# Table loads, one-hot products and a layer of 64 samples in a recommendation tower: where they are issued and how they are tiled

## Chip, cores and metric

One core of a Trainium2 chip runs the whole program once. The metric is the device time of an execution in microseconds; the median over several executions counts. A profiled execution beside them gives the trace.

## The reference

512 samples have one id in each of 32 tables (1000, 1250 or 12500 rows of 256 floats). The rows picked make `e` of 512 x 32 x 256. Then:

```python
dots = jnp.einsum('bnd,bmd->bnm', e, e)      # 32 x 32 per sample
z = dots[:, iu, ju]                          # the 496 above the diagonal
h = jnp.concatenate([z, dense_ctx], axis=1)  # 512 x 512
h = jnp.maximum(h @ W_top1 + b_top1, 0.0)    # 512 wide
h = jnp.maximum(h @ W_top2 + b_top2, 0.0)    # 256 wide
y = h @ W_top3                               # 512 x 1
```

All of it is in fp32.

## The kernel before

**Units.** The samples are worked in 32 units of 16. A unit has 512 embedding rows, gathered by four indirect DMAs of 128 rows (line 258, GpSimd's queue) into a ring `emb` of RING = 6 units. GpSimd waits with unit u until the transposes of unit u - 6 are done. TensorE transposes each gathered part in two chunks (line 482) into PSUM, VectorE evicts chunk 0 and ScalarE chunk 1 into `embT` (helper at line 203), and 64 small matmuls in four strips of 32 columns make the Gram matrices of the 16 samples (line 499, `gram`). After every fourth unit (SPREADS; two or one at the end) `place_dots` copies the results out of PSUM into `dots` (helper at line 196), 16 copies: ScalarE takes t = 0 and 1, VectorE t = 2 and 3, eight each.

**Picked tables.** For eight tables of 1000 rows the rows of the last 256 samples (units 16 to 31) are not gathered but made on TensorE, so these units have three gathered parts. A table is loaded whole, 1000 rows as 125 partitions x 8 rows x 256 (`load_table`, line 217, SyncE's queue) into one of RAW = 3 buffers `raw`. ScalarE rounds it to its high part (line 281), VectorE subtracts for the low part (line 396) and makes eight one-hot matrices of 125 x 256 from the ids (line 404); `pick(f, c)` (line 516) multiplies the two parts by the one-hots, 16 matmuls for each chunk c. VectorE evicts chunk 0, ScalarE chunk 1 (helper at line 209) into `pickedT`. From unit 16 on VectorE copies the picked columns from there into `embT` (line 386), behind its eviction. The products stand in units 2 to 8 and 10 (PICK_AT), between the transposes: part 0 of the unit, Gram matrix of the unit before, chunk 0 of the product, parts 1 to 3, chunk 1.

**The layers.** `layer1(b)` (line 538), `layer2` (line 577) and `layer3` (line 585) follow in batches of 8, 8, 8, 4, 2 and 2 units: the first three in units 9, 17 and 25, batch 3 (64 samples) in unit 29. For 128 and 64 samples layer 1 has the weights as the stationary operand and the dots as the moving one, 64 instructions. For the last two batches of 32 samples it is turned round (`layer1_strips`, line 550): the dots are stationary, in four strips of 32 columns beside each other, and 256 columns of w1 move; `take_part` evicts the four partial sums, and `gather_strips` (line 564) adds them by a matmul with four stacked identities `ident4`.

**Order.** Each engine's order is written out by hand, in a loop over the units; semaphores count the steps. SyncE's queue: ids, the row numbers of the one-hots, the 256 ids of all eight tables to all partitions (1 MB), the ids of one separate part, a wait for the second gather, the dense inputs, tables 0 to 2, w1 in eight DMAs (line 228), w2, then 128 loads of single rows for unit 30, and among these, after waits on ScalarE and VectorE, tables 3 to 7. ScalarE in a unit with product f: `take_embT`, `split_table(f + 1)`, `take_pick(f)`. VectorE there: `take_embT`, `take_pick(f)`, `split_table(f + 1)`, `one_hots(f + 1)`.

Of the kernel before, what the change touches and what calls it, by code (L numbers as in the profile page):

```python
# [2 lines left out]
FIELDS = 32  # L3
# [5 lines left out]
P = 128  # L9
# [10 lines left out]
RING = 6  # L20
# [8 lines left out]
TABLE_P = PICKED_ROWS // ROWS_EACH  # L29
# [4 lines left out]
PICK_AT = {u: f for f, u in enumerate((2, 3, 4, 5, 6, 7, 8, 10))}  # L34
PICKS_UNTIL = (7, 8, 8, 8, 8, 8)
RAW = 3
# [4 lines left out]
STRIPPED = (4, 5)  # L41
# [18 lines left out]
def build_program(nc, tables, ids, single_ids, picked_ids, slot_rows, picked_tables, dense_t, w1_in, b1_in, w2_in, b2_in, w3_in, y_out):  # L60
# [10 lines left out]
    with ExitStack() as ctx:  # L71
# [29 lines left out]
        ident4 = sbuf("ident4", [P, FIELDS])  # L101
        w1 = sbuf("w1", [P, JO, HIDDEN1])
# [23 lines left out]
        ident4_ready = sem("ident4_ready")  # L126
        rows_ready = sem("rows_ready")
        picked_here = sem("picked_here")
        slot_row_here = sem("slot_row_here")
# [82 lines left out]
        def _(sp):  # L212
            def load_table(f):
                if f >= RAW:
                    sp.wait_ge(high_done, f - RAW + 1)
                    sp.wait_ge(low_done, f - RAW + 1)
                sp.dma_start(raw[0:TABLE_P, f % RAW, :, :], picked_tables[f]).then_inc(raw_here[f % RAW], 16)
# [3 lines left out]
            sp.dma_start(picked_sb[:, :, :], picked_ids.partition_broadcast(P)).then_inc(picked_here, 16)  # L221
# [3 lines left out]
            for f in range(RAW):  # L225
                load_table(f)
# [37 lines left out]
        def _(act):  # L264
# [60 lines left out]
            for u in range(UNITS):  # L325
                take_embT(u)
                if u in PICK_AT:
                    if PICK_AT[u] + 1 < len(PICKED):
                        split_table(PICK_AT[u] + 1)
                    take_pick(PICK_AT[u])  # L330
                if u in (9, 17, 25):
                    clip_h2(u // 8 - 1)
                    take_y(u // 8 - 1)
                if u == 29:
                    clip_h2(3)
                    take_y(3)
# [354 lines left out]
```

## Time and profile before

| what | value |
|---|---|
| median of 3 executions | 253.05 us |
| lowest and highest | 252.98 and 257.58 us |
| the profiled execution, its own time | 255.44 us |
| its span, first to last instruction | 253.6 us |
| mean granted TensorE clock, share of full speed | 0.82 |
| busy: TensorE, VectorE, ScalarE, GpSimd | 170.9, 93.9, 64.7, 115.3 us |
| moved by DMA | 27.14 MB |

Durations are read from the profiled execution, so a sum is made against its 255.44 us. Its time lies 2.4 us above the median, and 1.8 us of it lie outside the span. PE is TensorE, PEld its weight load, DVE VectorE, ACT ScalarE, POOL GpSimd, SP SyncE; a q behind the name is the engine's instruction queue. L203 is line 203 of the kernel. A line of a helper stands for all that call it; the names out<-in tell them apart.

### The profile page before, as it was taken

The numbers are of one execution on the slowest core, as the hardware profiler recorded it, in microseconds if no ns is written. First come the engines' busy times: TensorE is split into PE (matmuls) and PEld (weight loads), VectorE is DVE, ScalarE is ACT, GpSimd is POOL, SyncE is SP. The second block draws the span as 40 slices with busy tenths as digits, with TensorE's granted clock in tenths as the row PEclk, the third lists the DMA queues.
The fourth block names the chain that finished last, engine by engine and source line by source line (L and its number), as shares of the span: only waits on it lengthen the run. The fifth ranks groups of instructions, "written<-read, shape, count | busy, mean of one in ns | idle before, by whom it ended". The sixth has DMA issues, their size and how long they took to land.

```text
span 253.6 us, 7110 instructions
## 1 busy us (share of the span) xinstructions
PE 170.9 (67%) x2984; PEld 154.2 (61%) x2984; DVE 93.9 (37%) x239; ACT 64.7 (26%) x159; POOL 115.3 (45%) x116
## 2 busy tenths in 40 slices
PE   0310296838009679296999576985869974999786
PEld 0200286838009568296988465974659954998575
DVE  1600418275044756386113424036250224002651
ACT  0002314150032240603023423024140224001642
POOL 4777878786101754423057777167775130000000
PEclk9999998867756887977999797998555998555797
DMA  5676676955433544513033333123333020000000
GB/s 188 174 211 207 199 226 185 255 172 193 156 126 125 165 145 136 154 64 86 7 88 82 112 98 111 50 65 107 106 106 106 0 65 3 3 0 0 3 4 0
DMA packets 8867, 27.14 MB, mean 107 GB/s; under 512 B 2714, under 2 KB 2971, under 8 KB 7708
## 3 DMA queue, kind: packets, MB, share of 16 engines
q0 software_dynamic: 5328, 14.56, 20.3%
q1 hardware_dynamic: 3076, 12.14, 14.3%
q8 instruction: 23, 0.38, 0.6%
q10 hardware_dynamic: 432, 0.00, 0.1%
q14 instruction: 8, 0.07, 0.1%
HBM read 26.69 MB, written 0.00 MB: 105 GB/s over the span
## 4 chain that ended last, share of the span: by engine, by line
PE 42%; DMA 23%; SPq 15%; DVE 12%; issue 4%; ACT 3%; POOL 0%; ACTq 0%; DVEq 0%
DMA raw<-in_tables 21%; PE mlp_ps L538 16%; SPq L228 13%; PE gram_ps L499 9%; PE embT_ps L482 6%; DVE dots L196 4%; PE mlp_ps L577 4%; DVE embT L203 3%; PE mlp_ps L516 3%; ACT high L281 2%; DVE embT L386 1%; DVE low L396 1%; DMA emb<-in_tables,rows 1%; SPq L229 1%; PE embT_ps L577 1%
## 5 line engine op out<-in xcount | busy, mean ns | idle before, releaser
L258 POOL DMA_INDIRECT emb<-in_tables,rows x111 | 114.8, 1034 | 89.1 <-PE embT_ps L482 57.7
L516 PE MATMUL mlp_ps<-onehot,high 125*128 125x256 f32 x128 | 41.1, 346 | 29.4 <-DVE onehot L404 29.4
L499 PE MATMUL gram_ps<-embT 128*32 128x32 f32 x2048 | 29.5, 214 | 34.6 <-DVE embT L203 18.0
L482 PE MATMUL embT_ps<-ident,emb 128*128 128x128 f32 x222 | 42.4, 333 | 13.9 <-DMA emb<-in_tables,rows 13.8
L499 PEld LDWEIGHTS gram_ps<-embT 128*32 128x32 f32 x2048 | 25.2, 124 | 43.3 <-DVE embT L203 20.1
L516 PEld LDWEIGHTS mlp_ps<-onehot,high 125*128 125x128 f32 x128 | 30.6, 239 | 30.4 <-DVE low L396 29.9
L538 PE MATMUL mlp_ps<-dots,w 128*128 128x128 f32 (+1 forms) x256 | 41.2, 341 | 2.2 <-ACT pickedT L209 2.2
L538 PEld LDWEIGHTS mlp_ps<-dots,w 128*128 128x128 f32 x256 | 40.5, 255 | 2.5 <-issue 2.3
L482 PEld LDWEIGHTS embT_ps<-ident,emb 128*128 128x128 f32 x222 | 31.4, 171 | 17.0 <-issue 8.5
L203 ACT ACTIVATE embT<-embT_ps 128x512 f32<-128x512 f32 (+1 forms) x32 | 17.4, 544 | 89.7 <-PE embT_ps L482 89.6
L516 PE MATMUL mlp_ps<-onehot,low 125*128 125x256 f32 x128 | 38.5, 326 | 0.0
L203 DVE COPY embT<-embT_ps 128x512 f32<-128x512 f32 (+1 forms) x32 | 19.9, 623 | 45.5 <-PE embT_ps L482 45.2
L396 DVE TENSOR_TENSOR low<-raw,high 125x2048 fp32r<-125x2048 f32 x8 | 18.3, 2293 | 42.8 <-ACT high L281 42.8
L516 PEld LDWEIGHTS mlp_ps<-onehot,low 125*128 125x128 f32 x128 | 30.5, 238 | 0.0
L196 DVE COPY dots<-gram_ps 32x112 f32<-32x112 f32 (+5 forms) x80 | 20.9, 261 | 11.5 <-PE gram_ps L499 10.5
L196 ACT ACTIVATE dots<-gram_ps 32x112 f32<-32x112 f32 (+5 forms) x80 | 19.5, 244 | 12.6 <-PE gram_ps L499 11.8
L281 ACT ACTIVATE high<-raw 125x2048 fp32r<-125x2048 f32 x8 | 15.3, 1908 | 17.6 <-DMA raw<-in_tables 15.0
L404 DVE TENSOR_SCALAR onehot<-picked_sb,slot_row 125x256 fp32r<-125x256 int32 x64 | 19.2, 373 | 0.0
L427 DVE TENSOR_SCALAR h1T<-mlp_ps,b 128x128 f32<-128x128 f32 (+2 forms) x10 | 2.7, 313 | 41.7 <-PE mlp_ps L538 40.9
L577 PE MATMUL mlp_ps<-h1T,w 128*128 128x128 f32 (+2 forms) x80 | 11.5, 305 | 0.0
L577 PEld LDWEIGHTS mlp_ps<-h1T,w 128*128 128x128 f32 x80 | 11.1, 220 | 0.1
L303 ACT ACTIVATE h1T<-mlp_ps,b 128x128 f32<-128x128 f32 (+2 forms) x10 | 2.9, 337 | 29.4 <-PE mlp_ps L538 28.7
(42 smaller groups left out, 47.6 us busy)
## 6 DMA issues: line engine op xcount, KB each, us to landing
raw<-in_tables SPq DMA_DIRECT2D x8, 1000.0 KB
w<-in_w SPq DMA_DIRECT2D x8, 256.0 KB, 19.1
emb_single<-in_tables SPq DMA_DIRECT2D x128, 1.0 KB
emb<-in_tables,rows POOLq DMA_INDIRECT x111, 6.3
picked_sb<-in_picked_ids SPq DMA_DIRECT2D x1, 1024.0 KB, 5.3
w<-in_w SPq DMA_DIRECT2D x1, 512.0 KB
ids_sb<-in_ids SPq DMA_DIRECT2D x1, 68.0 KB, 2.0
dots<-in_dense_t SPq DMA_DIRECT2D x1, 64.0 KB, 1.8
```

What stands on the lines that cost most here:

```text
L196: return copy(dst, src.rearrange("i g j -> i j g"), *args)
L203: return copy(dst, src, *args)
L228: sp.dma_start(w1[:, j, :], w1_in[:, j, :]).then_inc(w1_here, 16)
L258: pool.indirect_dma_start(emb[:, u % RING, g, :], None, tables, bass.IndirectOffsetOnAxis(rows[:, g, u:u + 1], 0),).then_inc(emb_here[u % ...
L281: act.activation(high[0:TABLE_P, f % SPLIT, :, :], raw[0:TABLE_P, f % RAW, :, :], ACT.Copy).then_inc(high_done, 1)
L396: dve.tensor_tensor(low[at, f % SPLIT, :, :], raw[at, f % RAW, :, :], high[at, f % SPLIT, :, :].bitcast(fp32), ALU.subtract).then_inc(low_ ...
L404: dve.tensor_scalar(onehot[0:TABLE_P, s, :], picked_sb[0:TABLE_P, f, :], float(PICKED_ROWS - 1), slot_row[0:TABLE_P, s:s + 1], ALU.min, AL ...
L482: last = pe.transpose(embT_ps[u % 2][c][:, g, :], src[:, P * c:P * (c + 1)], ident[:, :])
L499: last = pe.matmul(gram_ps[k % 2][FIELDS * t:FIELDS * (t + 1), slot, :], e, e, start=(c == 0), stop=(c == CHUNKS - 1))
L516: last = pe.matmul(pick_ps(c), part[0:TABLE_P, f % SPLIT, s, P * c:P * (c + 1)], onehot[0:TABLE_P, s, :], start=(s == 0 and n == 0), stop= ...
L538: last = pe.matmul(h1_ps(b, m), w1[:, j, P * m:P * (m + 1)], dots[:, j, columns(b)], start=(j == 0), stop=(j == JO - 1))
L577: last = pe.matmul(h2_ps(b, m), w2[:, c, P * m:P * (m + 1)], h1T[:, c, 0:n], start=(c == 0), stop=(c == M1 - 1))
```

## The change

A table is loaded as 128 partitions x 8 rows (24 rows of the next table come with it and are never picked), and all that reads it works on 128 partitions. SyncE issues tables 0 to 2; ScalarE issues the others, each right behind the split of a table, into the buffer that the split before freed. The ids for the one-hots come in two DMAs, those of table 0 first, and table 0 is issued ahead of the wait for the gathers. The products move from units 2 to 8 and 10 to units 2, 4, 6, 8, 10, 12, 14 and 15; the low part of the next table is made a unit later than the one-hots. RING is 8. Two parts are transposed ahead of the Gram matrix instead of one. VectorE copies the picked columns ahead of the eviction. `place_dots` is cut in two halves, for four-unit placements the second in the unit after. Layer 1 of batch 3 becomes `layer1_strips` with two strips of 64 columns and two stacked identities `ident2`, its layers 2 and 3 move to unit 30, and the clips of batch 4 move behind the loop.

```diff
-RING = 6
+RING = 8
-PICK_AT = {u: f for f, u in enumerate((2, 3, 4, 5, 6, 7, 8, 10))}
-PICKS_UNTIL = (7, 8, 8, 8, 8, 8)
+PICK_AT = {u: f for f, u in enumerate((2, 4, 6, 8, 10, 12, 14, 15))}
+PICKS_UNTIL = (4, 8, 8, 8, 8, 8)
-STRIPPED = (4, 5)
+STRIPPED = (3, 4, 5)
+PLACE_AT = [[k for k, (first, n) in enumerate(SPREADS) if first + n - 1 == u] for u in range(UNITS)]
+PLACE_REST_AT = [[k for k, (first, n) in enumerate(SPREADS) if first + n - (0 if n == 4 else 1) == u]
+                 for u in range(UNITS)]
...
@@ SyncE
             def load_table(f):
-                if f >= RAW:
-                    sp.wait_ge(high_done, f - RAW + 1)
-                    sp.wait_ge(low_done, f - RAW + 1)
-                sp.dma_start(raw[0:TABLE_P, f % RAW, :, :], picked_tables[f]).then_inc(raw_here[f % RAW], 16)
+                sp.dma_start(raw[:, f % RAW, :, :], picked_tables[f]).then_inc(raw_here[f % RAW], 16)
...
-            sp.dma_start(picked_sb[:, :, :], picked_ids.partition_broadcast(P)).then_inc(picked_here, 16)
+            sp.dma_start(picked_sb[:, 0, :], picked_ids[0, :].partition_broadcast(P)).then_inc(picked_here, 16)
+            load_table(0)
...
+            sp.dma_start(picked_sb[:, 1:, :], picked_ids[1:, :].partition_broadcast(P)).then_inc(picked_rest_here, 16)
-            for f in range(RAW):
+            for f in range(1, RAW):
                 load_table(f)
...
             for i in range(0, SINGLE_ROWS, AT_ONCE):
-                if i // AT_ONCE + RAW < len(PICKED):
-                    load_table(i // AT_ONCE + RAW)
@@ ScalarE, split_table(f)
-                act.activation(high[0:TABLE_P, f % SPLIT, :, :], raw[0:TABLE_P, f % RAW, :, :],
+                act.activation(high[:, f % SPLIT, :, :], raw[:, f % RAW, :, :],
                                ACT.Copy).then_inc(high_done, 1)
+                if 1 <= f <= len(PICKED) - RAW:
+                    act.wait_ge(high_done, f)
+                    act.wait_ge(low_done, f)
+                    act.dma_start(raw[:, (f - 1) % RAW, :, :],
+                                  picked_tables[f - 1 + RAW]).then_inc(raw_here[(f - 1) % RAW], 16)
...
-            def place_dots(k):
+            def place_dots(k, t):
                 first, n = SPREADS[k]
                 act.wait_ge(gram_done, first + n)
-                for t in (0, 1):
-                    for q in range(STRIPS):
-                        last = spread(act.activation, k, t, q, ACT.Copy)
-                last.then_inc(dots_act, 1)
+                for q in range(STRIPS):
+                    last = spread(act.activation, k, t, q, ACT.Copy)
+                if t == 1:
+                    last.then_inc(dots_act, 1)
...
@@ ScalarE, the loop
+                if u == 29:
+                    take_part(3)
                 take_embT(u)
                 if u in PICK_AT:
-                    if PICK_AT[u] + 1 < len(PICKED):
-                        split_table(PICK_AT[u] + 1)
                     take_pick(PICK_AT[u])
+                if u == 30:
+                    clip_h2(3)
+                    take_y(3)
+                for k in PLACE_AT[u]:
+                    place_dots(k, 0)
+                if u in PICK_AT and PICK_AT[u] + 1 < len(PICKED):
+                    split_table(PICK_AT[u] + 1)
...
+                for k in PLACE_REST_AT[u]:
+                    place_dots(k, 1)
@@ VectorE, take_embT(u)
-                dve.wait_ge(transposed, u + 1)
...
-                last = evict(dve.tensor_copy, u, 0)
                 if u >= PICKED_UNIT:
+                    dve.wait_ge(pick_dve, len(PICKED))
+                    dve.wait_ge(pick_act, len(PICKED))
...
+                    dve.tensor_copy(embT[:, u % HELD, :, :, FIELDS - len(PICKED):],
+                                    pickedT[:, :, at:at + UNIT, :])
+                dve.wait_ge(transposed, u + 1)
+                evict(dve.tensor_copy, u, 0).then_inc(embT_dve, 1)
@@ VectorE, the loop
+                if u == 29:
+                    take_part(3)
                 take_embT(u)
                 if u in PICK_AT:
                     take_pick(PICK_AT[u])
-                    if PICK_AT[u] + 1 < len(PICKED):
+                if u == 30:
+                    clip_h2(3)
+                for k in PLACE_AT[u]:
+                    place_dots(k, 2)
+                if u in PICK_AT and PICK_AT[u] + 1 < len(PICKED):
+                    one_hots(PICK_AT[u] + 1)
+                    if u + 1 in PICK_AT:
                         split_table(PICK_AT[u] + 1)
-                        one_hots(PICK_AT[u] + 1)
+                if u - 1 in PICK_AT and u not in PICK_AT and PICK_AT[u - 1] + 1 < len(PICKED):
+                    split_table(PICK_AT[u - 1] + 1)
...
+                for k in PLACE_REST_AT[u]:
+                    place_dots(k, 3)
...
-                if u == 28:
+                if u == 29:
                     clip_h1(3)
                 if u == 30:
                     take_part(4)
-                    clip_h1(4)
+            clip_h1(4)
@@ TensorE, layer1_strips(b)
+                n = UNIT * BATCHES[b][1]
+                strips = P // n
                 for h in range(2):
-                    for j in range(0, JO, STRIPS):
-                        for t in range(STRIPS):
-                            last = pe.matmul(part_ps(b, h)[FIELDS * t:FIELDS * (t + 1), :],
+                    for j in range(0, JO, strips):
+                        for t in range(strips):
+                            last = pe.matmul(part_ps(b, h)[n * t:n * (t + 1), :],
...
@@ TensorE, the loop
             for u in range(1, UNITS - 1):
-                transposes(u, (0,))
+                transposes(u, (0, 1))
                 gram(u - 1)
...
                 if u == 29:
-                    layer1(3)
-                transposes(u, range(1, gathered_parts(u)))
+                    layer1_strips(3)
+                if u == 30:
+                    layer2(3)
+                transposes(u, range(2, gathered_parts(u)))
...
                 if u == 29:
-                    layer2(3)
+                    gather_strips(3)
+                if u == 30:
                     layer3(3)
...
             gram(u - 1)
+            transposes(u, (1,))
             layer1_strips(4)
-            transposes(u, (1,))
+            transposes(u, (2,))
             gather_strips(4)
-            transposes(u, (2,))
             gram(u)
```

## Rows read from the trace of the kernel before

**Rows 1.** The page, part 4: the chain that ended last, shares by line.
```profile
DMA raw<-in_tables 21%; PE mlp_ps L538 16%; SPq L228 13%; PE gram_ps L499 9%; PE embT_ps L482 6%; DVE dots L196 4%; PE mlp_ps L577 4%; DVE embT L203 3%; PE mlp_ps L516 3%; ACT high L281 2%; DVE embT L386 1%; DVE low L396 1%; DMA emb<-in_tables,rows 1%; SPq L229 1%; PE embT_ps L577 1%
```

**Rows 2.** Waits: who for whom, us in total, times, longest us.
```profile
ACT L281 <- DMA raw<-in_tables: 23.7, 1, 23.7
...
ACT high L281 <- DMA raw<-in_tables: 15.0, 3, 10.9
```

**Rows 3.** Windows: stretch, us, busy of each engine, PEclk, DMA share, GB/s.
```profile
66.00:80.00 14.00, 3.92 (x18) 3.96 (x19) 4.40 (x9) 2.44 (x2) 0.00 (x0) 0.52 0.33 129
4.00:6.00 2.00, 0.00 (x0) 0.00 (x0) 0.00 (x0) 0.00 (x0) 1.42 (x2) 1.00 1.00 393
```

**Rows 4.** Timeline of SyncE: start us, us, engine line op, count.
```profile
8.00 1.12 SPq L217 DMA_DIRECT2D raw<-in_tables  x3
9.17 34.23 SPq L228 DMA_DIRECT2D w<-in_w  x8
...
45.98 2.12 SPq L217 DMA_DIRECT2D raw<-in_tables  x1
```

**Rows 5.** The chain in order of time: start us, us, what.
```profile
45.98 25.36 DMA raw<-in_tables
...
85.68 28.92 DMA raw<-in_tables
```

**Rows 6.** Timeline of VectorE around the product of unit 5.
```profile
80.82 0.69 DVE L203 COPY embT<-embT_ps 128x512 f32<-128x512 f32 x1 [3.05 <-PE embT_ps L482]
...
83.32 2.29 DVE L396 TENSOR_TENSOR low<-raw,high 125x2048 fp32r<-125x2048 f32 x1 [1.24 <-ACT high L281]
85.53 2.53 DVE L404 TENSOR_SCALAR onehot<-picked_sb,slot_row 125x256 fp32r<-125x256 int32 x8
90.50 0.69 DVE L203 COPY embT<-embT_ps 128x512 f32<-128x512 f32 x1 [2.45 <-PE embT_ps L482]
```

**Rows 7.** The chain in order of time: product halves, slow and fast.
```profile
76.08 3.75 PE mlp_ps L516 x16
...
133.40 1.92 PE mlp_ps L516 x16
```

**Rows 8.** Timeline of VectorE, evictions of plain units, dots and picked columns.
```profile
144.96 0.69 DVE L203 COPY embT<-embT_ps 128x512 f32<-128x512 f32 x1 [2.89 <-PE embT_ps L482]
147.31 0.69 DVE L203 COPY embT<-embT_ps 128x512 f32<-128x512 f32 x1 [1.66 <-PE embT_ps L482]
...
173.48 2.39 DVE L196 COPY dots<-gram_ps 32x112 f32<-32x112 f32 x8 [0.89 <-PE gram_ps L499]
175.90 0.56 DVE L203 COPY embT<-embT_ps 128x384 f32<-128x384 f32 x1
176.38 0.28 DVE L386 COPY embT<-pickedT 128x256 f32<-128x256 f32 x1
```

**Rows 9.** Timeline of TensorE from 154 us: layer 1 of batches 1 to 4.
```profile
156.16 8.66 PE L538 MATMUL mlp_ps<-dots,w 128*128 128x128 f32 x64
...
191.64 9.65 PE L538 MATMUL mlp_ps<-dots,w 128*128 128x128 f32 x64
...
215.09 13.92 PE L538 MATMUL mlp_ps<-dots,w 128*128 128x64 f32 x64
...
239.06 1.93 PE L550 MATMUL mlp_ps<-w,dots 128*32 128x256 f32 x32
```

**Rows 10.** Timeline of GpSimd: one gather and the gap before it.
```profile
6.03 0.95 POOL L258 DMA_INDIRECT emb<-in_tables,rows  x1 [0.30 <-issue]
```

**Rows 11.** The page, part 6, DMA issues: median us to landing last.
```profile
emb<-in_tables,rows POOLq DMA_INDIRECT x111, 6.3
```

**Rows 12.** Windows, ten microseconds each, columns as in rows 3.
```profile
200.00:210.00 10.00, 8.37 (x228) 6.88 (x227) 3.14 (x9) 2.16 (x6) 2.84 (x3) 1.00 0.15 41
...
220.00:230.00 10.00, 10.00 (x50) 10.00 (x49) 0.58 (x3) 0.62 (x3) 0.00 (x0) 0.50 0.00 0
```

More of the change, by code:

```diff
@@ L333, in _ @@
                     take_y(u // 8 - 1)
-                if u == 29:
-                    clip_h2(3)
-                    take_y(3)
-                for k, (first, n) in enumerate(SPREADS):
-                    if first + n - 1 == u:
-                        place_dots(k)
+                for k in PLACE_REST_AT[u]:
+                    place_dots(k, 1)
                 if u in (8, 16, 24):
                     clip_h1(u // 8 - 1)
-                if u == 28:
+                if u == 29:
                     clip_h1(3)
@@ L373, in _ @@
                 at = slice(FIELDS * t, FIELDS * (t + 1))
-                last = dve.tensor_copy(ident4[at, :], ident[at, at])
-            last.then_inc(ident4_ready, 1)
+                dve.tensor_copy(ident4[at, :], ident[at, at])
+            for t in range(2):
+                at = slice(P // 2 * t, P // 2 * (t + 1))
+                last = dve.tensor_copy(ident2[at, :], ident[at, at])
+            last.then_inc(stacks_ready, 1)
             dve.wait_ge(b1_here, 16)
@@ L410, in take_pick, with place_dots @@
                 evict_pick(dve.tensor_copy, f, 0).then_inc(pick_dve, 1)
-            def place_dots(k):
+            def place_dots(k, t):
                 first, n = SPREADS[k]
                 dve.wait_ge(gram_done, first + n)
-                for t in (2, 3):
-                    for q in range(STRIPS):
-                        last = spread(dve.tensor_copy, k, t, q)
-                last.then_inc(dots_dve, 1)
+                for q in range(STRIPS):
+                    last = spread(dve.tensor_copy, k, t, q)
+                if t == 3:
+                    last.then_inc(dots_dve, 1)
             def take_part(b):
@@ L515, in pick @@
                     for n, part in enumerate((high, low)):
-                        last = pe.matmul(pick_ps(c), part[0:TABLE_P, f % SPLIT, s, P * c:P * (c + 1)],
-                                         onehot[0:TABLE_P, s, :],
+                        last = pe.matmul(pick_ps(c), part[:, f % SPLIT, s, P * c:P * (c + 1)],
+                                         onehot[:, s, :],
                                          start=(s == 0 and n == 0), stop=(s == ROWS_EACH - 1 and n == 1))
@@ L563, in gather_strips @@
                         pe.wait_ge(part_dve, done)
-                    last = pe.matmul(h1_ps(b, m), part_sb[:, P * m:P * (m + 1)], ident4[:, :],
+                    last = pe.matmul(h1_ps(b, m), part_sb[:, P * m:P * (m + 1)], stack[:, :],
                                      start=True, stop=True)
@@ L640 @@
     assert all(tables[f].shape[0] == PICKED_ROWS for f in PICKED)
-    picked_ids = a["ids"][PICKED_FROM:, PICKED].T.reshape(-1)
+    picked_ids = a["ids"][PICKED_FROM:, PICKED].T
     ids = ids_in.reshape(UNITS, UNIT, PARTS, JO).transpose(1, 3, 2, 0).reshape(P, PARTS, UNITS)
@@ L666 @@
     arrays = {
-        "tables": np.concatenate([tables[f] for f in ORDER], axis=0),
+        "tables": np.concatenate([tables[f] for f in ORDER + ORDER[:1]], axis=0),
         "ids": np.concatenate([ids.reshape(P, -1), last_row, first_row], axis=1).astype(ids_in.dtype),
```

35 lines of the change are left out of this document (14 added, 21 removed).

## The prediction

> **What bounds the kernel now.** I read the chain of waits first: the table loads hold 21% of it and SyncE's issues of w1 (line 228) another 13% [rows 1], a third of the span, more than any one line of TensorE. The waits by engine say where: ScalarE stood 23.7 us before the first table and 15.0 us before three later ones [rows 2]. The windows say why. From 66 to 80 us the gathers pause and tables are nearly all that moves: the DMA engines are busy for 0.33 of their time at 129 GB/s, about five of sixteen; at 4 to 6 us, when the list of ids goes to 128 partitions, the share is 1.00 at 393 GB/s [rows 3]. The tables are the transfers over 125 partitions. Behind the first three stand the eight w1 issues, 34.23 us, and only then the fourth table, at 45.98 us [rows 4]; it lands 25.36 us later, the last 28.92 us after its issue [rows 5].
>
> TensorE is fed by a serial ring on VectorE: evict the transposes, evict the product, low part, one-hots [rows 6]. A product has two halves of 16 matmuls, 3.75 us at the slow clock and 1.92 at the fast one [rows 7]; with a gap before each, one half falls in each level: 3.75 + 1.92 + 0.7 of transposes = 6.4 us. From 156.2 us on the loop is transposes, eviction, Gram matrix, and every fourth unit TensorE waits for 2.39 us of placing dots [rows 8, 9].
>
> **The change part by part; the loads.** A table now goes to 128 partitions. The cost of its landing is not in the trace: from below 1.05 MB at 393 GB/s, 2.7 us [rows 3], from above the 28.9 us of now [rows 5]. I take 3 to 8, nearest to the row over 128 partitions. The Trainium skill, "DMA: Bandwidth & Descriptors", section on why a DMA increments its semaphore by 16, says that the engines used are the largest number up to 16 that divides both outer sizes: 5 for 125, 16 for 128. The 0.33 agrees for 125, no table over 128 is in this trace, and by the rule alone rival (c) below could not happen. Table 3 is issued by ScalarE after it has split table 1, three microseconds after product 0 ends, and is needed two products later, some 25 us: the spread products hide even the old 25 us. So the two edits cover each other, and what is late next is not a load but VectorE's ring.
>
> The issue on ScalarE: five, at 0.37 us each as SyncE's into an empty queue (1.12 for three); a full one took 4.3 us (34.23/8) [rows 4]. Its two waits are already met (that low part preceded the last product). Behind it in ScalarE's queue stand half of the dots and the next eviction, which the Gram matrix and so TensorE need. VectorE is busy for 0.69 + 2.29 us there, which hides about 1.1 us of it: 0 at 0.37, 5 x 3.2 = 16 us if full. I take 0.37, since one or two tables at most are in that queue. SyncE loses the loads from among its 128 row loads; these end earlier and are wanted at unit 30.
>
> Start: ids of table 0 alone, then table 0, then at about 8 us the other ids and tables 1 and 2. Product 0 stands in unit 2, whose twelfth gather is issued at 3.4 + 11 x 1.25 = 17.1 us (0.95 and 0.30 each [rows 10]) and lands 6.3 us later, the median [rows 11], at 23.4. High, low and one-hots of table 0 and two more copies of ident are done before 16 us, hidden. Product 0 ends at about 28.6 us. If the tables, now on all engines, delay gathers, this moves by at most the 4 us of one more wait; GpSimd needs 16 x 5 = 80 us for the first sixteen units, well ahead of what follows. The ring of 8 costs nothing and gains nothing here.
>
> **The products spread out.** From the end of a product to the end of the next, by rows 6 to 8: one-hots 2.53, eviction of the unit between 0.69, low 2.29, product 6.4 = 11.9 us for two units. Now a product with its unit takes 9.6 (embT evictions at 80.82 and 90.50 us [rows 6]) and a plain unit 2.35 (144.96 to 147.31 [rows 8]): 12.0. Spreading them is worth nothing by itself. The placing is halved: the first half (1.2 us) comes before the low part, after a Gram matrix (0.8) and ScalarE's eviction (0.35 later): 14.3 us; the second half after the next one-hots: 13.1. Layer 1 of the first batch comes between: 2.53 + 1.2, then 9.0 of matmuls (between the 8.66 and 9.65 of [rows 9]), clip, eviction, low and clip 3.9, 1.6 of TensorE, product 6.4: 24.7. The last two stand in units 14 and 15: 2.53 + 2.29 + 6.4 = 11.2. So product ends at 28.6, 42.9, 56.0, 70.3, 95.0, 109.3, 122.4 and 133.6 us. Then transposes 0.6, Gram 0.8, dots 1.2, the copy 0.28, eviction 0.56, Gram 1.1: layer 1 of batch 1 starts at 138.1 us, where it now starts at 156.2 [rows 9]. Saved: 18.1 us.
>
> **Units 16 to 31.** Two transposes instead of one stand ahead of the Gram matrix and the copy of the picked columns (0.28 [rows 8]) ahead of the eviction, so both lie beside other work: a unit falls from 2.3 us to 1.8 at the fast clock (eviction 0.56, Gram 0.76, two transposes 0.35, 0.1 of semaphores), and to 2.35 at the slow one. Without that cover they cost 0.35 and 0.28 us a unit as now. The Gram matrix now stands behind a second gathered part, so a late gather would hold it too; GpSimd is units ahead here (3 x 1.25 us a unit, and the layers give it 12 us each time). The copy's new wait for the last products is met by then. A placement holds TensorE for 1.2 instead of 2.39 us, its second half lies mostly beside the next Gram matrix. Stretch by stretch: 168.0 to 191.6 us (two placements) now 23.7, then 16.4 fast, 18.4 with half of it slow, which I take: 5.3 saved. Layers 1 to 3 of batch 2: 0.5. 204.4 to 215.1: 2.2.
>
> Layer 1 of 64 samples: now 13.92 us at a clock of 0.50 [rows 9, 12]. Instead 32 matmuls of 256 columns, two beside each other. Four beside each other took 1.93 for 32 [rows 9]; two are not in the trace: 1.9 from below, 7.6 from above if they don't overlap, each doubled at the slow clock. I take 3.8, and 5.8 with the first part slow, as the 9.65 us layer 1 that began slow [rows 9]. Added: the eviction of the parts (0.2 of it seen), the gathering 1.05, 0.5 of clips behind the dots on VectorE; layer 2 moves behind the Gram matrix of unit 29 and waits for these dots (1.9, which TensorE waits for now too). In all 17 us from 215.1, for 24.0 now: 7 saved. 
>
> **Sum.** 18.1 + 5.3 + 0.5 + 2.2 + 7 + 0.6 = 33.7 us. The profiled execution took 255.44 us (span 253.6), so 221.7; it was 2.4 us above the median of the runs, 253.05, so on that scale 219 us.
>
> **Rivals.** (a) The clock stays up. Smaller gaps speak for it (1.2 us of dots instead of 2.39), the gaps of 3 us before each product against. Products at 4.5 instead of 6.4 in about six places, 11 us; the halves taken as slow above, 5: 203 us. (b) The clock stays down in the second half, as from 214 to 236 us (0.50 in 220 to 230 though TensorE was busy throughout, 1.00 in 200 to 210 [rows 12]), and small waits that a sum forgets: 2 more in the units, 6 in batch 3, 3 for strips that overlap less: 230 us. (c) The loads stay as slow as now, because it was not the 125 partitions: table 0 costs some 2 us, table 3 up to 4: 225 us, little, by the cover above. (d) Slower: ScalarE is held at each issue until the queue has drained, as SyncE was. Three tables and w1 held it for 34.23 us, some 11.4 us a table [rows 4]. Beyond the 1.1 us hidden that is 5 x 10.3 = 52 us, 271 us. It decides from 34/5 + 1.1 = 8 us an issue; against it is that SyncE's first three went out in 1.12 us, and that there is one table at a time here.
>
> **How the numbers follow.** Forecast 0.60 (211 to 227 us), (a) 0.13, (b) 0.16, (c) 0.05 (the share of 0.33 against 1.00 speaks against it [rows 3]), (d) 0.06. The range 205 to 233 holds the forecast, (b), (c) and a part of (a). A measurement of this kernel tells about 2% from no change. Below 248 lie all but (d), 0.94; of (d)'s 0.06 half falls to issues of 7 to 9 us, which end within 2%: faster 0.94, same 0.03, slower 0.03.
>
> **What would show it.** Right: a DMA share near 1 while tables 0 to 2 land; no wait of ScalarE for a table after the first; product ends some 12 to 14 us apart, with VectorE's low part as the releaser; layer 1 of batch 1 near 138 us; units of about 1.8 us after it; strips of batch 3 in 4 to 6 us. Wrong: issues on ScalarE's queue of microseconds each, TensorE waiting for gathers in units 2 to 15, a product that starts on a table's landing, or layer 1 of batch 1 later than 150 us.

## The result and the profile after

The changed kernel took 231.94 us, the median of four runs (228.86 to 233.33), beside 253.01 for the kernel before on the same chip; the ratio is 0.91, 95% interval 0.8986 to 0.9213. That is 21 us where 34 were forecast. The profiled execution was the fastest one, 228.86 us with a span of 227.1, 3.1 us under its median. Executions more than 1.5% above the fastest of their kernel count in the medians but not in the ratios, so the two can differ.

The chain of waits, shares of the span by line (the page, part 4); it answers to [rows 1]:
```profile
PE mlp_ps L535 17%; PE mlp_ps L557 11%; POOL emb L260 8%; PE gram_ps L518 7%; DVE low L409 7%; PE embT_ps L501 7%; DVE onehot L418 7%; DVE dots L201 6%; PE mlp_ps L599 4%; DVE embT L208 3%; PE mlp_ps L571 3%; DMA emb<-in_tables,rows 3%; PE embT_ps L571 2%; ACT dots L201 1%; DMA ids_sb<-in_ids 1%
```
The tables and w1's issues, a third of the chain of before, have left it. VectorE's low part (line 409, 1% before) and one-hots (line 418, not in the list before) now hold 7% each. GpSimd's gathers are new with 8%, all of it in the first 33 us.

The waits (who for whom, us in total, times, longest), for [rows 2]:
```profile
PE mlp_ps L535 <- DVE low L409: 17.4, 6, 3.8
PE embT_ps L501 <- DMA emb<-in_tables,rows: 16.1, 8, 10.2
ACT L283 <- DMA raw<-in_tables: 9.9, 1, 9.9
```
ScalarE waits for the first table alone, 9.9 us instead of 23.7, and for no later one. (Part of that is the earlier issue of table 0: with the width alone, experiment 1, this wait is 13.2 us.) The median landings (the page, part 6, last number), the timeline of SyncE for [rows 4] and a window of ten microseconds for [rows 3] say why:
```profile
raw<-in_tables ACTq DMA_DIRECT2D x5, 1024.0 KB, 5.7
raw<-in_tables SPq DMA_DIRECT2D x3, 1024.0 KB, 7.9
```
```profile
11.30 0.91 SPq L219 DMA_DIRECT2D raw<-in_tables  x2
12.25 6.02 SPq L232 DMA_DIRECT2D w<-in_w  x8
```
```profile
12.00:22.00 10.00, 4.03 (x75) 2.31 (x73) 4.57 (x7) 2.17 (x3) 7.86 (x8) 1.00 0.98 383
```
A table lands in 5.7 us where [rows 5] had 25.36 and 28.92; while tables 1 and 2 and the weights move, the DMA share is 0.98 at 383 GB/s, and the eight issues of w1 behind them hold SyncE for 6.02 us instead of 34.23. The Trainium skill, "DMA: Bandwidth & Descriptors", section on why a DMA increments its semaphore by 16, gives 16 engines for 128 partitions; the 0.98 agrees, as the 0.33 of before did for 125.

The ring on VectorE (its timeline; in brackets the idle time before) around the product of unit 10, for [rows 6]:
```profile
96.71 2.55 DVE L418 TENSOR_SCALAR onehot<-picked_sb,slot_row 128x256 fp32r<-128x256 int32 x8 [0.68 <-PE mlp_ps L535]
99.18 0.68 DVE L208 COPY embT<-embT_ps 128x512 f32<-128x512 f32 x1
100.93 1.18 DVE L201 COPY dots<-gram_ps 32x112 f32<-32x112 f32 x4 [1.07 <-PE gram_ps L518]
102.12 2.29 DVE L409 TENSOR_TENSOR low<-raw,high 128x2048 fp32r<-128x2048 f32 x1
109.00 0.69 DVE L208 COPY embT<-embT_ps 128x512 f32<-128x512 f32 x1 [4.58 <-PE embT_ps L501]
```
One-hots, eviction, a Gram matrix, dots, low part, and only then the product: each stands behind the one before, and after the low part VectorE idles 4.58 us while TensorE works.

TensorE's timeline, layer 1 of batches 1 and 3 to 5, for [rows 9]:
```profile
140.20 8.57 PE L557 MATMUL mlp_ps<-dots,w 128*128 128x128 f32 x64 [0.28 <-DVE dots L201]
...
191.71 4.72 PE L571 MATMUL mlp_ps<-w,dots 128*64 128x256 f32 x32
208.84 2.94 PE L571 MATMUL mlp_ps<-w,dots 128*32 128x256 f32 x32
217.82 3.56 PE L571 MATMUL embT_ps<-w,dots 128*32 128x256 f32 x32
```
Layer 1 of batch 1 starts at 140.2 us (156.2 before), that of 64 samples on two strips takes 4.72 us (13.92), and the four strips, 1.93 at 239.06 us [rows 9], take 2.94 and 3.56. The chain in order of time shows this end:
```profile
191.36 0.31 DVE dots L201
191.71 4.72 PE mlp_ps L571 x32
196.43 0.37 PE embT_ps L501 x2
...
200.61 0.53 ACT h1T L310 x2
201.19 3.68 PE mlp_ps L599 x16
...
213.01 0.78 PE gram_ps L518 x50
215.40 0.47 ACT h1T L310 x2
215.92 1.97 PE mlp_ps L599 x16
```
The strips start with the last dot and the transposes follow at once. Then TensorE stops for a clip (line 310) at 200.6 us and again at 215.4: layer 2 waits 2.41 and 2.15 us. From 191 to 226 us the granted clock is 0.74:
```profile
191.00:226.00 35.00, 28.47 (x430) 20.35 (x418) 10.80 (x45) 10.24 (x44) 0.00 (x0) 0.74 0.01 2
```

### The profile page after: what moved, and what is told of

It is laid out like the page before. It is cut to its first block, busy times and chain, and to the rows that moved or that the text cites. A ratio compares the mean times of both kernels' runs of the same rounds, so it can differ in the third digit from the quotient of the medians.

```text
span 227.1 us, 7074 instructions
## 1 busy us (share of the span) xinstructions
PE 164.1 (72%) x2960; PEld 142.2 (63%) x2960; DVE 95.4 (42%) x242; ACT 64.7 (28%) x160; POOL 117.0 (52%) x116
## 3 DMA queue, kind: packets, MB, share of 16 engines
q0 software_dynamic: 5328, 14.56, 20.9%
## 4 chain that ended last, share of the span: by engine, by line
PE 55%; DVE 24%; POOL 8%; issue 6%; DMA 4%; ACT 2%; DVEq 0%; ACTq 0%
PE mlp_ps L535 17%; PE mlp_ps L557 11%; POOL emb L260 8%; PE gram_ps L518 7%; DVE low L409 7%; PE embT_ps L501 7%; DVE onehot L418 7%; DVE dots L201 6%; PE mlp_ps L599 4%; DVE embT L208 3%; PE mlp_ps L571 3%; DMA emb<-in_tables,rows 3%; PE embT_ps L571 2%; ACT dots L201 1%; DMA ids_sb<-in_ids 1%
## 5 line engine op out<-in xcount | busy, mean ns | idle before, releaser
L535 PE MATMUL mlp_ps<-onehot,high 128*128 128x256 f32 x128 | 43.4, 360 | 17.4 <-DVE low L409 17.4
L535 PEld LDWEIGHTS mlp_ps<-onehot,high 128*128 128x128 f32 x128 | 32.8, 256 | 18.2 <-DVE low L409 18.1
L208 ACT ACTIVATE embT<-embT_ps 128x512 f32<-128x512 f32 (+1 forms) x32 | 17.4, 543 | 86.7 <-PE embT_ps L501 86.7
L535 PE MATMUL mlp_ps<-onehot,low 128*128 128x256 f32 x128 | 41.0, 341 | 0.0
L518 PEld LDWEIGHTS gram_ps<-embT 128*32 128x32 f32 x2048 | 25.1, 122 | 25.0 <-DVE embT L208 18.8
L535 PEld LDWEIGHTS mlp_ps<-onehot,low 128*128 128x128 f32 x128 | 32.6, 255 | 0.0
L201 DVE COPY dots<-gram_ps 32x112 f32<-32x112 f32 (+5 forms) x80 | 20.9, 261 | 16.8 <-PE gram_ps L518 15.7
L557 PE MATMUL mlp_ps<-dots,w 128*128 128x128 f32 x192 | 25.0, 297 | 3.6 <-DVE dots L201 3.6
L557 PEld LDWEIGHTS mlp_ps<-dots,w 128*128 128x128 f32 x192 | 24.5, 212 | 3.9 <-issue 3.1
L418 DVE TENSOR_SCALAR onehot<-picked_sb,slot_row 128x256 fp32r<-128x256 int32 x64 | 20.3, 388 | 5.8 <-PE mlp_ps L535 5.8
L409 DVE TENSOR_TENSOR low<-raw,high 128x2048 fp32r<-128x2048 f32 x8 | 18.3, 2287 | 0.2
L283 ACT ACTIVATE high<-raw 128x2048 fp32r<-128x2048 f32 x8 | 15.5, 1932 | 0.0
L214 ACT ACTIVATE pickedT<-mlp_ps 128x256 f32<-128x256 f32 x8 | 5.2, 649 | 11.5 <-PE mlp_ps L535 11.5
```

What stands on the lines that cost most here:

```text
L201: return copy(dst, src.rearrange("i g j -> i j g"), *args)
L208: return copy(dst, src, *args)
L283: act.activation(high[:, f % SPLIT, :, :], raw[:, f % RAW, :, :], ACT.Copy).then_inc(high_done, 1)
L409: dve.tensor_tensor(low[:, f % SPLIT, :, :], raw[:, f % RAW, :, :], high[:, f % SPLIT, :, :].bitcast(fp32), ALU.subtract).then_inc(low_don ...
L418: dve.tensor_scalar(onehot[:, s, :], picked_sb[:, f, :], float(PICKED_ROWS - 1), slot_row[:, s:s + 1], ALU.min, ALU.is_equal).then_inc(one ...
L518: last = pe.matmul(gram_ps[k % 2][FIELDS * t:FIELDS * (t + 1), slot, :], e, e, start=(c == 0), stop=(c == CHUNKS - 1))
```

## The experiments

Medians of the runs, with the ratio to the kernel before beside it and its interval. The kernel before measured 252.85, 251.62 and 252.34 us beside the three groups, each on a chip of its own: experiments 1 to 4, 6 to 9, and 5 with 10 to 12. RING = 8 and the ids in two DMAs were not taken out by themselves. The table has one profiled execution each, in us: the starts of layer 1 of batches 1 and 3, and the span.

| kernel | median | batch 1 | batch 3 | span |
|---|---|---|---|---|
| before | 253.0 | 156.2 | 215.1 | 253.6 |
| changed | 231.9 | 140.2 | 191.7 | 227.1 |
| 1 width alone | 222.8 | 122.0 | 180.2 | 220.4 |
| 2 narrow tables | 251.5 | 161.3 | 213.2 | 248.3 |
| 3 clips ahead | 220.6 | 140.0 | 191.5 | 216.6 |
| 4 products dense | 221.8 | 129.0 | 185.3 | 221.4 |
| 5 narrow, w1 first | 245.5 | 152.2 | 206.2 | 239.2 |
| 6 low parts and clips ahead | 201.2 | 119.8 | 174.7 | 199.9 |
| 7 products dense, clips ahead | 210.0 | 127.6 | 181.9 | 208.2 |
| 8 copy late, clips ahead | 219.6 | 138.5 | 191.2 | 215.7 |
| 9 no strips in batch 3, clips ahead | 230.1 | 140.1 | 195.0 | 229.1 |
| 10 as 6, tables by SyncE | 200.4 | 122.2 | 176.1 | 201.8 |
| 11 as 6, dots in one unit | 202.0 | 113.8 | 172.3 | 197.7 |
| 12 as 6, copy late | 198.7 | 119.0 | 171.4 | 196.0 |

**1. The width alone**, in the kernel before.
```diff
-TABLE_P = PICKED_ROWS // ROWS_EACH
+TABLE_P = P
...
-first_row + PICKED_ROWS * (n + 1), :]
+first_row + PICKED_ROWS * n + P * ROWS_EACH, :]
```

> The kernel before with one edit: tables go to 128 partitions; queue, order and units of the products stay. Theory (the 125 partitions made the loads slow, and the loads were a third of the chain): ScalarE's waits for tables fall from 23.7 + 15.0 us to about 10 in all, and the low part and the product of unit 5 no longer start on a landing, so some 25 to 30 us go: 222 to 230 us, as much as the whole change. Rival 1 (SyncE's order, w1 ahead of table 3, was the cause, not the width): 245 to 253 us. Rival 2 (gathers bound it next, with a ring of 6 and all loads on all engines): 235 to 245 us, with TensorE waiting for gathers.

Measured: 222.81 us, ratio 0.8955 [0.8811, 0.9098]. The one edit brings 30 us by the medians and 26 by the ratio. Its four runs (222.2 to 224.6 us) all lie under the fastest of the changed kernel (228.9), so the rest of the change costs time, 9 us by the medians. SyncE's eight issues of w1 take 5.78 us here, with the old order. VectorE's timeline of it shows the dense ring at work:
```profile
54.70 0.65 DVE L209 COPY pickedT<-mlp_ps 128x256 f32<-128x256 f32 x1
56.59 2.30 DVE L396 TENSOR_TENSOR low<-raw,high 128x2048 fp32r<-128x2048 f32 x1 [1.24 <-ACT high L281]
58.81 2.51 DVE L404 TENSOR_SCALAR onehot<-picked_sb,slot_row 128x256 fp32r<-128x256 int32 x8
63.77 0.69 DVE L203 COPY embT<-embT_ps 128x512 f32<-128x512 f32 x1 [2.45 <-PE embT_ps L482]
64.37 0.66 DVE L209 COPY pickedT<-mlp_ps 128x256 f32<-128x256 f32 x1
```
64.37 - 54.70 = 9.7 us for a unit with its product, and 2.45 us of idle time on VectorE before an eviction: a placement of dots (2.39 [rows 8]) fits in there. The unit that has one takes 83.64 - 73.95 = 9.7 us as well.

**2. The change with tables over 125 partitions.** All slices of tables, high and low parts and one-hots end at partition 125.
```diff
+TABLE_P = PICKED_ROWS // ROWS_EACH
...
-sp.dma_start(raw[:, f % RAW, :, :], ...)
+sp.dma_start(raw[0:TABLE_P, f % RAW, :, :], ...)
```

> The changed kernel with tables over 125 partitions again, all else as changed. Theory (the spread products hide even slow loads, about 25 us between two tables): at most 2 to 6 us above the changed kernel, 230 to 238 us, the rise in table 0 and in gathers that meet tables for longer. Rival (the width is the gain): 245 us or more, ScalarE waiting 10 us and more for tables after the first.

Measured: 251.49 us, ratio 1.0112 [0.9945, 1.028]: without the width the change is worth nothing. SyncE's timeline, then TensorE's:
```profile
13.61 32.69 SPq L233 DMA_DIRECT2D w<-in_w  x8
```
```profile
97.64 9.67 PE L558 MATMUL mlp_ps<-dots,w 128*128 128x128 f32 x64 [16.27 <-DMA w<-in_w]
```
Tables 3 to 7 are hidden by the spread products, as the prediction said. The theory that the two edits cover each other has fallen all the same: table 0 is some 9 us later (ScalarE waits 18.9 us for it), table 2 is 4.0 us late, and layer 1 of batch 0 waits 16.27 us for w1, issued behind two slow tables. That layer starts 20.0 us later than in the change (97.6 for 77.6 us); product 3, the last ahead of it, ends 6.8 us later (80.0 for 73.2), so w1 is the larger part.

**3. The clips of batches 3 and 4 ahead of the dots**, on both engines.
```diff
                 take_embT(u)
+                if u == 29:
+                    clip_h1(3)
+                if u == 31:
+                    clip_h1(4)
...
-                if u == 29:
-                    clip_h1(3)
...
-            clip_h1(4)
             clip_h2(4)
```

> The changed kernel with the clips of layer 1 of batches 3 and 4 ahead of the placing of dots on ScalarE and VectorE, instead of behind it. Theory (the tail is longer than forecast since layer 2 of these batches waits for clips that stand behind eight copies of dots, 2.4 and 2.15 us, and the clock falls in these gaps): both waits go, and 5 to 8 us with them, 222 to 226 us where the changed kernel has 229 to 232. Rival (the dots are needed before the next layer 1 anyway, the wait only moves): within 2 us.

Measured: 220.57 us, ratio 0.8855 [0.8745, 0.8965], 11 us under the change, more than expected. Up to layer 1 of batch 3 the two executions agree within 0.5 us. The chain of it in order of time, and the last 25 us as a window:
```profile
191.51 4.71 PE mlp_ps L573 x32
...
197.87 0.69 PE gram_ps L520 x50
198.56 1.93 PE mlp_ps L601 x16
...
203.32 1.86 PE mlp_ps L573 x32
...
207.16 1.90 PE mlp_ps L601 x16
209.06 1.86 PE embT_ps L573 x32
```
```profile
191.00:216.00 25.00, 22.57 (x414) 17.07 (x404) 10.71 (x44) 9.96 (x43) 0.00 (x0) 0.91 0.01 3
```
Layer 2 follows the Gram matrix at once. From the strips of batch 3 to the end it is 25.1 us instead of 35.4. The two waits were 4.6 us together; the other 5.7 go with the clock: 0.91 instead of 0.74, strips of 1.93 us instead of 2.94 and 3.56, layer 2 of 1.93 instead of 3.68.

**4. The products back in units 2 to 8 and 10**, with the order of before on VectorE and ScalarE around them.
```diff
-PICK_AT = {u: f for f, u in enumerate((2, 4, 6, 8, 10, 12, 14, 15))}
+PICK_AT = {u: f for f, u in enumerate((2, 3, 4, 5, 6, 7, 8, 10))}
...
                     take_pick(PICK_AT[u])
+                    if PICK_AT[u] + 1 < len(PICKED):
+                        split_table(PICK_AT[u] + 1)
+                        one_hots(PICK_AT[u] + 1)
...
```

> The changed kernel with the products in units 2 to 8 and 10 again and the order of split, eviction and one-hots of before; loads over 128 partitions, ScalarE's issues and all else as changed. Theory of the prediction (spreading is worth nothing by itself: 9.6 us for a unit with product and 2.35 for a plain one against 12 to 13 for the two): within 4 us of the changed kernel. Rival 1 (early products overlap low part with the second half of the product, and the halved dots no longer stand ahead of the low part): 4 to 10 us faster. Rival 2 (the gathers of units 9 to 15 come too late when these units follow at 2.4 us each): 5 us or more slower.

Measured: 221.75 us, ratio 0.8797 [0.8587, 0.9008], 10 us under the change. Spreading, as it was done, costs 10 us.

**5. Narrow tables, with w1 and w2 ahead of tables 1 and 2 in SyncE's queue** (experiment 2, and this):
```diff
-            for f in range(1, RAW):
-                load_table(f)
             for j in range(JO):
                 sp.dma_start(w1[:, j, :], w1_in[:, j, :]).then_inc(w1_here, 16)
             sp.dma_start(w2[:, :, :], w2_in).then_inc(w2_here, 16)
+            for f in range(1, RAW):
+                load_table(f)
```

> The changed kernel with its tables over 125 partitions (251.5 us), and with layer 1's and layer 2's weights issued ahead of tables 1 and 2 in SyncE's queue instead of behind them. Theory (what the narrow loads cost is the weights behind them in SyncE's queue): the eight issues of w1 take under 15 us instead of 32.7, layer 1 of batch 0 no longer waits 16.3 us for them and starts by 85 us (97.6 without the exchange), and the time falls by 8 to 15 us, to 236 to 244. Rival 1 (w1 is slow by itself or beside the gathers, whatever stands ahead of it): its issues keep 25 us or more, tables 1 and 2 start behind them and come later, and the time is 250 or more. Rival 2 (table 1, now later, holds the second product): w1 is quick, but product 1 ends after 55 us (before the exchange 47), and the time stays within 248 to 255.

Measured: 245.52 us (241.0 to 249.21), ratio 0.9763 [0.9643, 0.9882], so 6 us under experiment 2 by the medians (some 9 by the ratios and by the spans), just above the theory's band. SyncE's timeline and ScalarE's:
```profile
13.22 4.24 SPq L231 DMA_DIRECT2D w<-in_w  x8
```
```profile
44.45 1.91 ACT L284 ACTIVATE high<-raw 125x2048 fp32r<-125x2048 f32 x1 [8.55 <-DMA raw<-in_tables]
```
The theory is right for the queue: 4.24 us for the same eight issues, no wait for w1. The second rival is right beside it: table 1 is now 8.55 us late, its product ends at 58.1 us instead of 49.8 (not the 47 of the expectation), and layer 1 of batch 0 starts at 91.6 us, not by 85. With narrow tables the exchange only chooses who waits.

**6. Clips ahead, and the split of table f in unit 2f - 1**, so that its low part stands beside the product before.
```diff
+SPLIT_AT = {2 * f - 1: f for f in range(1, len(PICKED))}
...
                     one_hots(PICK_AT[u] + 1)
-                    if u + 1 in PICK_AT:
-                        split_table(PICK_AT[u] + 1)
-                if u - 1 in PICK_AT and u not in PICK_AT and PICK_AT[u - 1] + 1 < len(PICKED):
-                    split_table(PICK_AT[u - 1] + 1)
                 if u in (9, 17, 25):
                     clip_h2(u // 8 - 1)
+                if u in SPLIT_AT:
+                    split_table(SPLIT_AT[u])
```

> The kernel with the clips ahead of the dots, and besides each table is split one product earlier: high and low part of table f in unit 2f - 1, so that the low part stands beside the product before and no longer between the one-hots and their product. Theory (after the loads, VectorE's ring one-hots, dots, eviction, low part, product sets the distance of products, 13 to 15 us): a distance of 10.5 to 12 us, seven of them, 14 to 20 us less than the 220.6 of the kernel with the clips alone: 200 to 207 us. Rival (gathers at 10 us for two units, or TensorE itself, are next and near): 212 to 220 us.

Measured: 201.18 us, ratio 0.7983 [0.7915, 0.805], 19 us under experiment 3. VectorE's timeline, and two halves of products from the chain:
```profile
95.57 2.29 DVE L411 TENSOR_TENSOR low<-raw,high 128x2048 fp32r<-128x2048 f32 x1 [1.94 <-ACT high L284]
```
```profile
94.66 1.93 PE mlp_ps L536 x16
...
104.50 2.11 PE mlp_ps L536 x16
```
The low part now starts beside a half of the product before (94.66 us), no longer behind it. TensorE's wait for it, 17.4 us in the change, is gone, and the half that came after that wait took 3.78 us in the change (at 104.47 us) and takes 2.11 here. From the end of the first product to that of the last it is 84.7 us instead of 105.3 (the last ends at 114.8 us, in the change at 135.1).

**7. Experiments 3 and 4 together.**

> Products in the old units and order, and the clips ahead of the dots, both at once. Theory (the two losses lie in different stretches, before and after layer 1 of batch 1, and add): 221.7 less 11 is 209 to 213 us. Rival (the gathers, with units 9 to 31 following fast, hold the second half instead): 215 us or more, with TensorE or ScalarE waiting on gathers.

Measured: 209.99 us, ratio 0.8346 [0.8292, 0.84]; the two add up. With the low part on the ring, spread products lose 10.6 us to dense ones (experiment 3); with it off the ring they beat these dense ones, which still have it on theirs, by 8.8 (experiment 6). Dense products with the low part moved were not run, so which order is the better then stays open. Layer 1 of batch 0 shows one more cost, of the halved dots:
```profile
90.47 9.27 PE L556 MATMUL mlp_ps<-dots,w 128*128 128x128 f32 x64 [5.77 <-DVE dots L201]
```
In experiment 1, with the dots in one piece, it starts at 85.0 us without such a wait and takes 7.38.

**8. On experiment 3, the copy of the picked columns behind the eviction again, and one transposed part ahead of the Gram matrix.**
```diff
-                transposes(u, (0, 1))
+                transposes(u, (0,))
...
```

> The kernel with the clips ahead, but the copy of the picked columns behind the eviction again and one transposed part ahead of the Gram matrix instead of two. Theory of the prediction (0.5 us a unit at the fast clock in 14 plain units of the second half, 0.3 in the units before): 5 to 9 us more than 220.6, 226 to 230 us, units of 2.3 us instead of 1.8. Rival (the clock: longer units stay fast or not by chance): within 3 us.

Measured: 219.62 us, ratio 0.8653 [0.857, 0.8736]: no difference that can be told, as the rival had it. Units of 2.3 us took the place of 1.8 us ones, but the windows of experiment 3 and of this one, in that order, show the clock giving it back:
```profile
140.00:191.00 51.00, 42.83 (x997) 37.51 (x1001) 17.84 (x53) 14.84 (x46) 19.40 (x21) 0.90 0.20 59
```
```profile
140.00:191.00 51.00, 40.83 (x997) 35.47 (x995) 17.60 (x54) 14.85 (x46) 19.03 (x20) 0.93 0.19 56
```
TensorE is busy for 2.0 us more in experiment 3 with as many instructions. Over the four executions of each the mean granted clock is 0.85 to 0.89 in experiment 3 and 0.89 to 0.90 here. (Units of 1.8 us are those at the fast clock; where it fell, experiment 3 has units of 2.3 to 2.5 us as well.)

**9. On experiment 3, batch 3 with layer 1 as before**, without strips.
```diff
-STRIPPED = (3, 4, 5)
+STRIPPED = (4, 5)
...
```

> The kernel with the clips ahead, but layer 1 of batch 3 with the weights stationary again, in unit 29, its layers 2 and 3 still in unit 30. Theory (64 matmuls that each load 128 columns of weights for 64 columns of dots, 13.9 us at the slow clock of that stretch, 7 to 8 at the fast one, against 4.7 for the strips and 1.0 for the gathering): 3 to 9 us more, 224 to 230 us. Rival (the strips gain nothing once gathering, clips and drains are paid): within 2 us of 220.6.

Measured: 230.06 us, ratio 0.9147 [0.908, 0.9214]: the strips are worth 9.5 us. TensorE's timeline:
```profile
194.95 13.92 PE L555 MATMUL mlp_ps<-dots,w 128*128 128x64 f32 x64 [0.21 <-DVE dots L201]
215.85 1.93 PE L569 MATMUL mlp_ps<-w,dots 128*32 128x256 f32 x32
```
From layer 1 of batch 3 to that of batch 4 it is 20.9 us here; with strips (experiment 3) 203.3 - 191.5 = 11.8.

**10 to 12, on experiment 6: the queue, the halved dots, the copy.** Tables 3 to 7 issued by SyncE between its row loads, the waits for their buffer with them, and ScalarE's issues gone:
```diff
             for i in range(0, SINGLE_ROWS, AT_ONCE):
+                if i // AT_ONCE + RAW < len(PICKED):
+                    load_table(i // AT_ONCE + RAW)
...
```

> The best version so far (201.2 us: low parts ahead, clips ahead of the dots) with tables 3 to 7 issued by SyncE between its single-row loads, as in the kernel before, instead of by ScalarE. Theory (the issuing queue is worth nothing once the loads are short, since with three buffers each load has a product's whole period to land): 199 to 204, no wait of ScalarE for a table after the third over 1 us. Rival (SyncE's issue stands behind single-row loads, or ScalarE's issue at its earliest moment is what keeps the tables early): ScalarE waits for tables by some us in all, and the time is 206 or more.

All eight dots copies of an engine in one unit again (in units 3, 7 and 11 the split still stands between the halves):
```diff
-first + n - (0 if n == 4 else 1) == u
+first + n - 1 == u
```

> The best version so far (201.2 us) with the scatter of a spread's dots in one piece again, 8 small copies on each of VectorE and ScalarE at the same unit, instead of half there and half a unit later. Theory (the second half stands in a unit that has room, so that halving keeps about 1 us from seven evictions): 203 to 208. Rival 1 (the evictions have slack of 2 units against the transposes, and halving is worth nothing): 200 to 203. Rival 2 (layer 1 waits for the second half, so that one piece is the better): 196 to 199, with layer 1 of batches 0 to 2 starting 1 to 2 us earlier behind its last gram.

And the edit of experiment 8:

> The best version so far (201.2 us) with the copy of the picked columns behind the eviction again and one transposed part ahead of the gram instead of two. With the clips alone moved, this edit was worth -1 us, inside the uncertainty. Theory (the same here: it is neither cost nor gain): 198 to 204, units of 2.3 us instead of 1.8 between 150 and 190 us. Rival 1 (the shorter unit is a gain that only the clock took back there; here the clock holds at 0.91): 206 to 212, at 16 units by 0.5 us. Rival 2 (the clock stays higher with the longer units, as it did there): 193 to 197.

Measured: 200.42 us (197.77 to 203.56; ratio 0.789 [0.778, 0.8]), 202.02 (199.53 to 204.01; 0.8042 [0.7951, 0.8133]) and 198.68 (196.47 to 203.88). None can be told from the 201.18 of experiment 6. The queue's theory holds, and so does that of the late copy; the halving's does not: whether dots go in one unit or two is worth nothing that shows. In one execution each, though, two effects of it stand against each other. Layer 1 of batch 0 in experiment 6 and in experiment 11:
```profile
69.03 10.05 PE L558 MATMUL mlp_ps<-dots,w 128*128 128x128 f32 x64 [3.77 <-DVE dots L202]
```
```profile
65.02 7.38 PE L558 MATMUL mlp_ps<-dots,w 128*128 128x128 f32 x64 [0.17 <-issue]
```
The second half stands behind eight one-hots on VectorE, and TensorE waits 3.77 us for it and then begins at the slow clock (granted 0.50 from 69 to 74 us); in one unit the dots are ready before, and the clock stays at 1.00. Layer 1 of batch 1 starts 6.0 us earlier so, and 3.6 of these are lost again up to batch 3. The late copy of experiment 12 repeats what experiment 8 showed of the clock: from layer 1 of batch 1 to that of batch 3 it is 52.4 us at a granted clock of 0.97, for 54.9 at 0.87 in experiment 6. The best kernels are these four, about 200 us, 31 under the change.

## Why the prediction came out as it did

The time lies in the range of 205 to 233 us, but above the forecast's own band of 211 to 227: 13 us above the forecast and nearest to rival (b)'s 230. Half of that rival's mechanism was there, the low clock and forgotten waits, but at the end of the kernel, not over its second half: from 140 to 191 us the clock was 0.90. Two steps failed: that spreading the products costs nothing against the old order, and the end, a gain in the sum that was a loss.

**The width** (step: a table lands in 3 to 8 us): right, 5.7 and 7.9. With the rest of the change in place it brings 251.5 - 231.9 = 20 us (experiment 2), alone 26 to 30 (experiment 1).

**"The spread products hide even the old 25 us ... the two edits cover each other"**: half right. Tables 3 to 7 were hidden, and rival (c)'s 225 us rested on that. It counted the tables and not what stands behind them in SyncE's queue: w1, which layer 1 of batch 0 wants. The price was 20 us, not the 6 of rival (c).

**ScalarE's issues** (0.37 us each, no cost): right, 0.33 us, and the other queue is no better or worse (experiment 10). Rival (d) fell with it.

**The ring**: its lengths were right within 1.3 us. Product ends forecast at 28.6, 42.9, 56.0, 70.3, 95.0, 109.3, 122.4 and 133.6 us came at 29.8, 45.0, 58.8, 73.2, 96.6, 110.8, 124.3 and 135.1, layer 1 of batch 1 at 140.2 for 138.1. Some 2 us are there from the second product on. Until 32.9 us the chain of the change runs over the gathers, one of them 2.58 us long on GpSimd while the tables and w1 move:
```profile
13.65 2.58 POOL emb L260
...
26.54 6.35 DMA emb<-in_tables,rows
```
TensorE waits for gathers in units 2 and 4, 3.2 us in all: a sign that the prediction had listed for wrong, within the 4 us that it had allowed. What failed is the sentence **"Spreading them is worth nothing by itself"**. It set 12.0 against 11.9 us without dots; the sum then added 1.2 us of dots to the spread ring (14.3 and 13.1), while in the dense one dots lie in VectorE's idle 2.45 us (experiment 1). So a pair of units went from 12.0 to about 14, and the 16.0 us saved up to batch 1 are the width's 34 (experiment 1) less 18 given back. Of these the spreading took 12.4 (layer 1 of batch 1 at 140.0 us spread, at 127.6 dense, experiments 3 and 7); the dense order with the other edits is still 5.6 us later than with the width alone (122.0), and its 5.77 us of wait for the halved dots are the likely reason, not tried alone in that order.

**Units 16 to 31** (5.3 + 0.5 + 2.2 = 8.0 us): measured 58.9 - 51.5 = 7.4 from layer 1 of batch 1 to that of batch 3. The number is near by luck. Units of 1.8 us were there, but the edits named for them bring nothing: without them (experiment 8) the stretch takes 191.2 - 138.5 = 52.7 us, and what they save goes in the clock. About half of the 7.4 is the clock itself, 0.90 for 0.79 before, at which TensorE is busy for 43.4 instead of 47.0 us with as many instructions; the sum had put the gain down to shorter units, and what raised the clock was not tried. The halved dots, the third edit there, do show: in one unit (experiment 11) the stretch takes 172.3 - 113.8 = 58.5 us, for 54.9 in experiment 6. But ahead of it they cost 6, where layer 1 of batch 0 waits for the second half, so over the kernel they bring nothing.

**Layer 1 of batch 3** (7 us): 24.0 - 17.1 = 6.9 in the trace, 9.5 by experiment 9. The Trainium skill, "TensorEngine Tiling (Array Packing)", Key Properties, says that a change of tiling mode drains TensorE. The timeline agrees, in small:
```profile
191.71 4.72 PE L571 MATMUL mlp_ps<-w,dots 128*64 128x256 f32 x32
196.36 0.44 PE L501 MATMUL embT_ps<-ident,emb 128*128 128x128 f32 x2
196.63 1.00 PE L586 MATMUL mlp_ps<-ident,part_sb 128*128 128x64 f32 x8
```
In one mode an instruction starts 0.17 us before the one ahead of it ends (196.63 against 196.36 + 0.44), behind the strips 0.07 (196.36 against 191.71 + 4.72). A change costs some 0.1 us here, not 0.3. The row at 239.06 us that the prediction leaned on shows no change: the Gram matrix ahead of it stands in the same strips of 32 columns.

**"The end: clips of batch 4 behind the last eviction, 0.6 saved"**: wrong in sign. The new place is behind the last unit's dots too, which the sum left out: 2.15 us of wait, and batch 3's clip another 2.41 (that one was in the sum), then slow strips. From batch 4's strips to the end it took 18.3 us instead of 14.5: 4.4 us above the forecast, and both clips together cost 11 (experiment 3).

**The sum.** In the traces the change saves 253.6 - 227.1 = 26.5 us for 33.7: 2.1 missing up to batch 1, 0.6 behind it, 0.1 in batch 3, 4.4 at the end. The other 5.5 us of the miss are the step from one execution to the medians: before's was 2.4 us above its median, after's 3.1 below.

## What to carry to other kernels

When a slow transfer is made fast, or only hidden, list what stands behind it in its queue and who wants that: here, with the loads hidden, the weights cost more than the tables. A new order is worked out against the old one with the same terms in both, the work that now lies in idle time (dots in a 2.45 us wait) included; and what feeds the matmuls, a low part of 2.3 us or a clip of 0.5, belongs ahead of what only has to be done some time. Work that is cut in two needs a look at who waits for the second half. An edit is tried alone: here the width held 26 to 30 us, two orderings took 21 back, and three edits showed no gain.

## What the chip showed that was not expected

A wait of TensorE cost about twice its length where the clock fell with it: two waits of 4.6 us together cost 10 to 11 (granted 0.74 for 0.91). And the reverse: units shortened from 2.3 to 1.8 us, with the clock at 0.90 for 0.93, came to no gain (experiment 8), nor at 0.87 for 0.97 (experiment 12). Eight issues of w1 hold SyncE for 32.69 us behind tables 1 and 2 over 125 partitions, 6.02 behind the two over 128, and 4.24 behind table 0 alone, narrow: an issue is short or long by what is ahead of it. In the chain of the change TensorE also stands for 1.26 us inside a Gram matrix at 156.82 us, where the profile shows nothing that it waits for; this stays open.
